# Splitting the remaining weight preparation of a two-layer transformer kernel into nine smaller pieces, with VectorE's half of each behind the next step's maxima

**Profiler page.** One profiled execution on the slowest core, in us unless ns is written; L12 is line 12 of the kernel. 1 busy time (PEld: TensorE's weight loads), 2 busy tenths in 40 slices (PEclk: granted clock), 3 DMA queues, 4 the chain that ended last, 5 costly groups with the idle time before them and its releaser, 6 DMA issues. The chain is left out here.

```text
span 2994.6 us, 90539 instructions
## 1 busy us (share of the span) xinstructions
PE 2910.2 (97%) x37583; PEld 1879.7 (63%) x37583; DVE 2337.0 (78%) x3946; ACT 1815.4 (61%) x3341; POOL 1952.5 (65%) x2137
## 2 busy tenths in 40 slices
PE   7999999999999999999999999999999999999985
PEld 3666666666666666666666666666666666666652
DVE  4678888878887878888778888778888878887774
ACT  4456665666665666666666665666665666665653
POOL 4666666666666666666666666666666666666661
PEclk9999999999999999999999999999999999999997
DMA  2012112222212222112222212221212221222211
GB/s 89 22 37 44 37 37 51 44 44 44 37 37 51 44 44 43 38 37 51 44 44 36 45 37 46 49 44 32 49 37 44 51 44 30 51 37 44 44 41 39
DMA packets 308314, 128.92 MB, mean 43 GB/s; under 512 B 280233, under 2 KB 298946, under 8 KB 307906
## 3 DMA queue, kind: packets, MB, share of 16 engines
q1 hardware_dynamic: 295618, 89.56, 16.3%
q0 software_dynamic: 12288, 33.57, 5.3%
HBM read 39.20 MB, written 16.78 MB: 19 GB/s over the span
## 5 line engine op out<-in xcount | busy, mean ns | idle before, releaser
L412 POOL TENSOR_TENSOR e_lo<-e_f,e_hi 128x1024 f16<-128x1024 f32 x256 | 545.8, 2132 | 21.9
L602 ACT ACTIVATE e_f<-scores 128x1024 f32<-128x1024 f32 x256 | 262.8, 1026 | 292.9 <-PE scores L921 270.0
L785 PE MATMUL ring<-xT_hi,w_hi 128*128 128x512 f16 x1024 | 388.6, 380 | 6.1 <-DVE k_lo L669 3.7
L533 ACT ACTIVATE q_hi<-ring,bias_qk 128x512 f16<-128x512 f32 x256 | 175.9, 687 | 352.7 <-PE ring L785 352.7
L785 PE MATMUL ring<-xT_lo,w_hi 128*128 128x512 f16 x1024 | 388.7, 380 | 0.0
L785 PE MATMUL ring<-xT_hi,w_lo 128*128 128x512 f16 x1024 | 388.6, 380 | 0.0
L398 POOL TENSOR_SCALAR_AFFINE_SELECT e_f<-e_f 128x1024 f32<-128x1024 f32 x256 | 281.3, 1099 | 149.7 <-ACT e_f L602 149.2
L763 DVE TENSOR_REDUCE neg_max<-scores 128x8 bf16<-128x1024 f32 x256 | 312.5, 1221 | 2.7 <-PE scores L951 1.9
L726 DVE TENSOR_REDUCE sum<-f 128x8 f32<-128x1024 f32 x256 | 309.5, 1209 | 4.8 <-ACT f L567 4.8
L669 DVE SCALAR_TENSOR_TENSOR q_lo<-ring,bias_qk,q_hi 128x512 f16<-128x512 f32 x256 | 191.9, 750 | 152.5 <-ACT q_hi L533 150.1
L748 DVE TENSOR_REDUCE neg_max<-scores 128x8 bf16<-128x1024 f32 x256 | 310.9, 1214 | 0.0
(11 more groups left out here) (152 smaller groups left out, 8596.1 us busy)
## 6 DMA issues: line engine op xcount, KB each, us to landing
out_dram<-y SPq DMA_DIRECT2D x32, 512.0 KB, 4.3
rows<-in_L_tok_weight_dram,idx POOLq DMA_INDIRECT x128
res<-in_L_tok_weight_dram,idx POOLq DMA_INDIRECT x128
qk2T<-qk SPq DMA_TRANSPOSE x128, 4.6
idx<-in_x_dram SPq DMA_DIRECT2D x64, 2.0 KB, 3.5
f<-in_L_attn_Wk_dram SPq DMA_DIRECT2D x1, 1024.0 KB, 5.3
f<-in_L_attn_Wq_dram SPq DMA_DIRECT2D x1, 1024.0 KB, 6.5
qk2T<-in_L_attn_Wo_dram SPq DMA_DIRECT2D x1, 1024.0 KB, 9.4
```

The source lines that it names most:

```text
L412: nc.gpsimd.tensor_tensor(e_lo[:, w % 2].rearrange("p b c n -> p (b c n)"), e_f[:, w % 2].rearrange("p b c n -> p (b c n)"), e_hi[:, w % 2 ...
L533: nc.scalar.activation(hi[:, n], b, ACT.Identity, bias=bias_qk[:, w, n:n + 1]).then_inc(high[kind], 1)
L602: nc.scalar.activation(e_f[:, w % 2].rearrange("p b c n -> p b (c n)"), AB[:], ACT.Exp, scale=SCALE1).then_inc(e_exp, 1)
L785: ins = MM(dst, x, w, start=n == 0, stop=n == 3 * len(a) - 1, skip_group_check=True)
```

**Starting point.**

| what | value |
|---|---|
| median of 3 runs | 2996.6 us (2995.93 to 2998.06) |
| profiled execution, its own time | 2996.39 us |
| its span, first to last instruction | 2994.6 us |
| mean granted clock of TensorE, share of 2.4 GHz | 0.992 |
| busy share: PE, DVE, ACT, POOL | 97%, 78%, 61%, 65% |

**Reference program.**

```python
h = weight[token_ids]                                  # [128, 128, 256]
h = h + attn(_layernorm(h), Wq, bq, Wk, bk, Wv, bv, Wo, bo)
h = h + ffn(_layernorm(h), Wq, Wk, Wv, Wo, Wff)
return h

# attn: 16 heads of 64, each token sees itself and the 64 before it
scores = einsum('bihd,bjhd->bhij', q, k) / sqrt(64)
scores = where((j > i) | (j < i - 64), -inf, scores)
out = einsum('bhij,bjhd->bihd', softmax(scores), v).reshape(b, s, 1024) @ Wo + bo

# ffn: 16 heads of 16, scores transposed, softmax over the queries
scores = einsum('bqd,bkd->bkq', q, k) / sqrt(256)
z = einsum('bkq,bkv->bqv', softmax(scores), v)          # heads joined again
z = gelu(l2_normalize(l2_normalize(z @ Wo) @ Wff))
```

**Patch.** Wo is no longer split at once in (-1, 5), but in four pieces of two of its eight chunks (128 x 512), with ScalarE's half at the end of the steps (0, 0) to (0, 3). The second layer's q, k and v weights follow in (0, 4) to (0, 6), and the two halves of `wf` in (0, 7) and (1, 0). ScalarE's half stays at the end of its step. VectorE's half moves into the next step, behind the maxima and behind the low parts of `FIRST`, ahead of everything else of that step. Only v's weights keep the old place. The copy of `c_all` goes with the first piece. TensorE's first `wo` waits for all four pieces, and its first second-layer scores also wait until ScalarE has read the product held in that PSUM bank.

```diff
-    SETUP = {(-1, 3): 1, (-1, 5): 2, (0, 1): 3, (0, 2): 4, (0, 3): 5, (0, 4): 6}
+    SETUP = {(-1, 3): "wv", (0, 0): 0, (0, 1): 1, (0, 2): 2, (0, 3): 3, (0, 4): 4, (0, 5): 5, (0, 6): 6, (0, 7): "wo2", (1, 0): "wf"}
...
             def highs(n):
...
-                elif n == 2:
-                    act.wait_ge(wo_in, 16)
-                    nc.scalar.activation(wo_hi[:], st_wo, ACT.Copy, scale=WS).then_inc(wo_high, 1)
-                elif n == 3:
+                elif n == "wo2":
                     nc.scalar.activation(wf_hi[:, :, 0:D], st_wo2, ACT.Copy, scale=WS).then_inc(wf_high, 1)
+                elif n == "wf":
                     act.wait_ge(wf_ps, 1)
                     nc.scalar.activation(st_wf[:].rearrange("p c n -> p (c n)"), EF[:, 0], ACT.Copy).then_inc(wf_f, 1)
                     act.wait_ge(wf_f, 1)
                     nc.scalar.activation(wf_hi[:, :, D:2 * D], st_wf[:], ACT.Copy, scale=WS).then_inc(wf_high, 1)
+                elif n < 4:
+                    act.wait_ge(wo_in, 16)
+                    nc.scalar.activation(wo_hi[:, 2 * n:2 * n + 2], st_wo[:, 2 * n:2 * n + 2], ACT.Copy,
+                                         scale=WS).then_inc(wo_high, 1)
...
             def lows(n):
...
-                elif n == 2:
-                    dve.wait_ge(wo_high, 1)
-                    low(wo_lo[:], st_wo, wo_hi[:]).then_inc(wo_ok, 1)
-                elif n == 3:
+                elif n == "wo2":
                     dve.wait_ge(wf_high, 1)
                     low(wf_lo[:, :, 0:D], st_wo2, wf_hi[:, :, 0:D]).then_inc(wf_ok, 1)
+                elif n == "wf":
                     dve.wait_ge(wf_high, 2)
                     low(wf_lo[:, :, D:2 * D], st_wf[:], wf_hi[:, :, D:2 * D]).then_inc(wf_ok, 1)
-                    dve.wait_ge(c_ps, 1)
-                    nc.vector.tensor_copy(c_all[:], EF[:, 1, 0:D]).then_inc(c_ok, 1)
-                    dve.wait_ge(consts, 7)
+                elif n < 4:
+                    dve.wait_ge(wo_high, n + 1)
+                    low(wo_lo[:, 2 * n:2 * n + 2], st_wo[:, 2 * n:2 * n + 2], wo_hi[:, 2 * n:2 * n + 2]).then_inc(wo_ok, 1)
+                    if n == 0:
+                        dve.wait_ge(c_ps, 1)
+                        nc.vector.tensor_copy(c_all[:], EF[:, 1, 0:D]).then_inc(c_ok, 1)
+                        dve.wait_ge(consts, 7)
...
                         if kind in ("x2T", "qk2", "k", "xT"):
                             rest(it, kind, d, n)
+                    if (it - (s == 0), (s - 1) % STEPS) in SETUP and (it, s) != (-1, 4):
+                        lows(SETUP[it - (s == 0), (s - 1) % STEPS])
...
-                    if (it, s) in SETUP:
-                        lows(SETUP[it, s])
+                    if SETUP.get((it, s)) == "wv":
+                        lows("wv")
...
-                        pe.wait_ge(wo_ok, 1)
+                        pe.wait_ge(wo_ok, 4)
...
                     pe.wait_ge(c_ok, 1)
+                    pe.wait_ge(wf_high, 2)
```

More of the change, by code:

```diff
@@ L487, in highs @@
             def highs(n):
-                if n == 0:
+                if n == "front":
                     act.wait_ge(w1_in[1], 16)
@@ L499, in highs @@
                     nc.scalar.activation(w1_hi[:, 0], st_w1[0], ACT.Copy, scale=WS).then_inc(w1_high, 1)
-                elif n == 1:
+                elif n == "wv":
                     act.wait_ge(w1_in[2], 16)
                     nc.scalar.activation(w1_hi[:, 2], st_w1[2], ACT.Copy, scale=WS).then_inc(w1_high, 1)
-                elif n == 2:
-                    act.wait_ge(wo_in, 16)
-                    nc.scalar.activation(wo_hi[:], st_wo, ACT.Copy, scale=WS).then_inc(wo_high, 1)
-                elif n == 3:
+                elif n == "wo2":
                     nc.scalar.activation(wf_hi[:, :, 0:D], st_wo2, ACT.Copy, scale=WS).then_inc(wf_high, 1)
+                elif n == "wf":
                     act.wait_ge(wf_ps, 1)
@@ L611, in iteration @@
                         highs(SETUP[it, s])
-            highs(0)
+            highs("front")
             iterations(nc.scalar, iteration)
@@ L767, in iteration @@
                             rest(it, kind, d, n)
-                    if (it, s) in SETUP:
-                        lows(SETUP[it, s])
-            lows(0)
+                    if SETUP.get((it, s)) == "wv":
+                        lows("wv")
+            lows("front")
             iterations(nc.vector, iteration)
```

**After the run.** The kernel needs nearly the same time, 0.23% less.

The changed kernel takes 2989.39 us (median of 9 runs, 2986.24 to 2992.53) against 2995.93 (median of 9, 2993.58 to 2998.06). The ratio is 0.9977, interval 0.9967 to 0.9987: 6.5 us won, where the sum had 10.1 (2986.5 from 2996.6). The time lies in the range that was given. The nine runs of this kernel spread over 6.3 us, those of the kernel before over 4.5, and where that spread comes from turned out to be the main lesson.

The account below looks back on a forecast made before the run. TensorE, busy 2662.70 of 2670 us from 130 us on, was the limit, so time won before that stays: 3.9 (front) + 6.8 (to o(7)) - 0.6 ((1, 1)) = 10.1, from 2996.6 to 2986.5; range 2984.4 to 2991.0.

Parts of the forecast that it names:

- the sum: All terms together: front 3.9, plus 6.8 won by o(7), less 0.6 in (1, 1), gives 10.1 off 2996.6.
- the front's wait: TensorE's q chunk waiting for k_lo near 40: 3.73 falls to about 1.5, 2.2 won, q starting at 38.5.
- I take the clock to stay up: another 1.7: At the front, the shorter wait for k_lo no longer lowers TensorE's clock, winning 1.7 more; front 3.9 in all.
- S(1): Start of step 1's score products (L935), first group, forecast 54.8; o(s) is the start of a step's o_f transposes (L863).
- It is nearest the 2.35 that kept the clock, so I take no fall: Step 2: a new 2.4 wait for e_lo at pv leaves the clock up; otherwise 1.7 lost. A 2.61 wait preceded the lower level.
- the forecast's own sign: In the changed profile, a clock at 0.50 anywhere after 40 would show the prediction wrong.
- The pieces on VectorE: Moved pieces take 0.68, mostly hidden by cover; first_norm 1.4 late in (0, 1), e_lo 0.4 in step 2, (1, 1) 0.6.
- Step 3, "S to o 4.56": Score products' start to o_f transposes' start, length 4.56 taken from undisturbed rows; gives S(3) = 77.7, o(3) = 82.3.
- Steps 6 and 7: GpSimd becomes tight: h starts at 105.0, not 103.2; pv of step 7 waits until 112.95; o(7) = 116.25, 6.8 won.
- The first: Rival: pieces going first delay GpSimd by 0.68 in (0, 2), (0, 5), (0, 6); 1.7 lost, 2988.2, chance 0.15.
- The third and fourth: Rivals: cover missing, six pieces on the path, 2990.6 to 2993.7, chance 0.13; those six at 1.93 each, 2998.1, chance 0.04.
- The second: Rival: the clock falls in step 2 or still at the front; 1.7 lost, 2988.2, chance 0.18.

Follow-up runs that it names:

- undisturbed: The changed kernel profiled a second time with nothing edited; this execution had no low clock stretch at the front or behind the 2.26 wait; 2986.31 us.
- second profile before: The kernel before, profiled once more with nothing edited; 2995.47 us.
- order alone: Pieces and steps as in the kernel before, only VectorE's half moved behind the next step's maxima and k_lo; 2987.86 us, ratio 0.9972.
- best_order: The changed kernel with the pieces of (0, 1), (1, 1) and (0, 6) put behind o_f; 2986.38 us, ratio 0.9966.
- first profile: The changed kernel's first profile, with low clock stretches at 25 to 33 and 69 to 74 us; device time 2990.47.
- split-only profile: Pieces and steps as in the changed kernel, but VectorE's half at the end of its own step as before; 2995.79 us, ratio 1.0001.
- warm_ramp: The changed kernel with unread extra products at three places of the front and nine ahead of pv in (0, 2); 2987.20 us, ratio 0.9968.
- keep_busy: The changed kernel with nine unread 128x512 products added ahead of the pv products in (0, 2); 2986.65 us, ratio 0.9967.

**Why the prediction was right, and where it was not.**

- **What bounds the kernel, and the front's wait:** right. The q chunk waits 1.57 (forecast 1.5) and, undisturbed, starts at 38.33 (38.5).
- **"I take the clock to stay up: another 1.7":** this step failed. It read the low stretch at 41 to 45 as the consequence of the 3.73 wait, to vanish with it. The second profile before shows that wait without it, and a low stretch at 23 to 31 instead; S(1) is the same. After the change the front has a low stretch in two of three profiles, at the first k chunk, where the change does nothing. So in those only the wait, 1.8 or so, is won there, and 3.9 only in an execution without a low stretch (S(1) 3.91 earlier).
- **"It is nearest the 2.35 that kept the clock, so I take no fall":** failed in the same way. The wait came as forecast (2.26 for 2.4), but behind it the clock fell in two of three profiles, 1.7 each. (Of the two limits, 2.35 and 2.61, neither holds: see the last section. The row at 99.42 is itself still 0.23; the products right behind it take 0.30 to 0.32.) By the forecast's own sign, the clock at 0.50 anywhere after 40, those two count against it.
- **The pieces on VectorE:** right, but for (0, 6). 0.68 in the plain steps, 1.16 for piece 0, first_norm 1.42 late (1.4), e_lo behind piece 1 by 0.32 (0.4), 0.51 at pv of (1, 2) (0.6). The piece of (0, 6), put at nothing, took 2.52 and stretched the addition ahead of h by 0.45.
- **Step 3, "S to o 4.56":** mis-sized. S(3) to o(3) took 5.00 (77.47 to 82.47). The length came from step 7; step 3 itself took 4.82 in the kernel before (79.98 to 84.80).
- **Steps 6 and 7:** the sum held (o(5) to o(7) 18.50, forecast 18.25), the way did not. I had h late by GpSimd's addition and then a wait at pv of step 7, which did not come. The late h was paid at once: `wo`'s PSUM bank is also that of the second half of pv, so TensorE waited 0.79 for h. Without a piece there it waits 0.33 (order alone) or 0.35 (best_order): that much is the addition's place behind e_lo, the rest the collision.
- **Rivals.** The first, VectorE and GpSimd in each other's way, happened in (0, 6), with the piece coming second: it ended 0.55 behind e_lo (104.70 against 104.15), and the addition took 1.17 for 0.72. That agrees with the exclusive lock that the Trainium skill states, page "SBUF — State Buffer", section "SBUF: two separate sides". The gathers of (0, 5) did not try it: the first began at 93.93, ahead of the piece at 94.32, and from there to the next select (98.77) they took 4.84, against 5.15 before. The forecast read the trace before as showing no piece ahead of a cast or of a gather, but it shows both:

```profile
65.86 1.29 POOL L409 CAST e_hi<-e_f 128x1024 f16<-128x1024 f32 x1 [0.17 <-POOL e_f L403]
...
97.85 1.33 POOL L471 DMA_INDIRECT res<-in_L_tok_weight_dram,idx  x1 [0.17 <-issue]
```

The cast begins while the piece at 65.57 runs and takes 1.29 instead of 1.04; the gather begins while the piece at 96.30 runs and takes 1.33, and 1.08 at 93.93, where none runs at its start. In best_order a gather that begins 0.08 behind a piece (117.81) takes 1.42, the next one 0.95. So such pieces do hold gathers up here, by up to 0.5. The third and fourth, pieces on the path, did not happen in the plain steps. The second, the clock, did, at both of its places.

The undisturbed execution is 9.5 ahead at pv of (1, 2), the sum less 0.6. That it still ends at 2986.31, 10.1 ahead, is luck: at GpSimd's last cast (2904.81 before, 2895.95 now) it is 8.9 ahead, and the other 1.2 comes behind that. There the clock is between 0.62 and 0.77 in every profile (2936 to 2984 us), and from that cast to the end of the span the twelve profiles take from 88.0 to 91.1 us. The median, 2989.39, lies between this execution and the first profile, which the low stretches hold 3.7 behind it at pv of (1, 2). Which executions have which is seen only in the profiled ones. The three of the nine runs with a mean granted clock of 0.994 are the three fastest, 2986.24 to 2986.82.

**What to carry to other kernels.**

Where a small job can stand anywhere in a step, what counts is what is queued behind it on its engine: behind the maxima these pieces were nearly free, ahead of them they cost all that they gained elsewhere, and ahead of first_norm they lengthened the wait for GpSimd's chain. Splitting the work did nothing by itself. One profile shows one draw of the clock: before you book a low stretch as the price of a wait, take a second profile of the same kernel.

**What the runs showed of the hardware that I had not expected.**

The length of a wait did not decide whether the clock fell behind it. Behind the same wait of 2.26 it fell in two executions and not in a third; behind 3.73 and 3.13 it fell in one profile and not in the other; 2.36 and 2.62 left it up in the split-only profile, and 2.77 did not. A low stretch at the first k chunk, before anything that the change touches, was worth up to 2.3 us of 2990; one at 15 to 20 us (warm_ramp) left S(1) where it is without any (54.78 against 54.77), and one near 2890 us (keep_busy) cost 1.6. VectorE's pieces and GpSimd's work held each other up in both orders: a piece behind e_lo took 2.52 instead of 0.68, and beside a piece `shift` took 0.82 instead of 0.26 and a gather 1.42 instead of 0.95.
